# Slot attention in a decoder kernel: weights in pieces, plain copies, sums on another engine, new orders of work

## What was changed

- The weights of the projections are laid out and loaded as four pieces (w, v, k, q), those of the gates as two and those of the convolutions as three. Each has a semaphore of its own, and its load waits for the last use of that piece alone.
- The loop over the heads is written with a hint on its back edge, on each engine.
- Masked copies on VectorE and packing copies on ScalarE walk "by step" (innermost over the blocks) at level 1 only. At levels 2 and 4 on VectorE and at level 2 on ScalarE they now have the plain order, innermost over the elements of a block.
- Of the six level sums of a group, GpSimd did three (distances 1, 2, 4) and VectorE three (8, 16, 32). Now GpSimd does five and VectorE the one of 32.
- The lists of TensorE, VectorE, ScalarE and GpSimd have a new order, and the PSUM banks are given out anew; the operations are otherwise the same.

```diff
-        WA = sb("wa", [128, 2, 512])
+        WA = sb("wa", [128, 4, 2, 128])
...
             @block.tensor
...
                     if before:
-                        pe.wait_ge(turned_a_by_act, m * 6 + 1)
-                        nc.tensor.matmul(PS[3][:, :], WFG[:, 128:256], G1T[:, gq * 1024 + 0:gq * 1024 + 0 + 512], start=True, stop=True).then_inc(gated_a_by_pe, 1)
+                        for c in range(2):
+                            last = nc.tensor.matmul(PS[4][:, :], WA[:, 1, c, :], XT[:, c, gq * 1024 + 512:gq * 1024 + 512 + 512], start=(c == 0), stop=(c == 1))
+                        last.then_inc(projected_b_by_pe, 1)
...
                     if before:
-                        pe.wait_ge(sum_a_by_dve, m * 3 + 3)
+                        pe.wait_ge(sum_a_by_dve, m * 1 + 1)
                         for j in range(4):
-                            last = nc.tensor.transpose(tile(PS[1], j), tile(QKa[:, 0:512], j), IDENT[:, :])
+                            last = nc.tensor.transpose(tile(PS[2], j), tile(QKa[:, 0:512], j), IDENT[:, :])
...
-                with pe.Fori(1, 16) as h:
+                with nc.Fori(1, 16, engines=[pe.engine], hint_back_edge=True) as h:
...
             @block.vector
...
-                        nc.vector.copy_predicated(rights_by_step(QKb[:, 512:1024], 2), packs_by_step(MASKS[:, 1, :].bitcast(I32), 2), packs_by_step(PS[5][:, 0:256], 2)).then_inc(weights_b_by_dve, 1)
+                        nc.vector.copy_predicated(rights(QKb[:, 512:1024], 2), packs(MASKS[:, 1, :].bitcast(I32), 2), packs(PS[7][:, 0:256], 2)).then_inc(weights_b_by_dve, 1)
...
-                        nc.vector.copy_predicated(rights_by_step(QKb[:, 512:1024], 4), packs_by_step(MASKS[:, 2, :].bitcast(I32), 4), packs_by_step(PS[7][:, 0:256], 4)).then_inc(weights_b_by_dve, 1)
+                        nc.vector.copy_predicated(rights(QKb[:, 512:1024], 4), packs(MASKS[:, 2, :].bitcast(I32), 4), packs(PS[6][:, 0:256], 4)).then_inc(weights_b_by_dve, 1)
...
                     if within:
                         if gp == 0:
-                            dve.wait_ge(conv_weights_dma, h * 16 + 16)
+                            dve.wait_ge(conv_v_dma, h * 16 + 16)
...
-                        nc.vector.tensor_tensor(rights(QKa[:, 0:512], 8), rights(QKa[:, 0:512], 8), packs(TMPa[:, 1, :], 8), ALU.add).then_inc(sum_a_by_dve, 1)
...
-                        nc.vector.tensor_tensor(rights(QKa[:, 0:512], 16), rights(QKa[:, 0:512], 16), packs(TMPa[:, 0, :], 16), ALU.add).then_inc(sum_a_by_dve, 1)
...
             @block.scalar
...
-                        nc.scalar.activation(packs_by_step(Gb[:, 1, :], 2), rights_by_step(GWVb[:, 0:512], 2), ACT.Copy).then_inc(packed_b_by_act, 1)
-                        nc.scalar.activation(packs_by_step(Pb[:, 1, :], 2), lefts_by_step(GWVb[:, 512:1024], 2), ACT.Copy).then_inc(packed_b_by_act, 1)
+                        nc.scalar.activation(packs(Gb[:, 1, :], 2), rights(GWVb[:, 0:512], 2), ACT.Copy).then_inc(packed_b_by_act, 1)
+                        nc.scalar.activation(packs(Pb[:, 1, :], 2), lefts(GWVb[:, 512:1024], 2), ACT.Copy).then_inc(packed_b_by_act, 1)
...
             @block.gpsimd
...
+                        pool.wait_ge(level_a_by_dve, m * 6 + 4)
+                        pool.wait_ge(sum_a_by_pool, m * 5 + 3)
+                        nc.gpsimd.tensor_tensor(rights(QKa[:, 0:512], 8), rights(QKa[:, 0:512], 8), packs(TMPa[:, 1, :], 8), ALU.add).then_inc(sum_a_by_pool, 1)
                         pool.wait_ge(wnorm_b_by_dve, m * 1 + 1)
                         nc.gpsimd.tensor_tensor(ssb[:, :], ssb[:, :], NEGHALF[:, :], ALU.pow).then_inc(wnorm_b_by_pool, 1)
+                        pool.wait_ge(level_a_by_dve, m * 6 + 5)
+                        pool.wait_ge(sum_a_by_pool, m * 5 + 4)
+                        nc.gpsimd.tensor_tensor(rights(QKa[:, 0:512], 16), rights(QKa[:, 0:512], 16), packs(TMPa[:, 0, :], 16), ALU.add).then_inc(sum_a_by_pool, 1)
...
             @block.sync
...
                 def load(h, again):
                     if again:
+                        sp.wait_ge(projected_a_by_pe, h * 16 - 3)
+                        sp.wait_ge(projected_b_by_pe, h * 16 - 3)
+                        sp.sem_inc(passed_by_sp, 1)
+                    nc.sync.dma_start(WA[:, 3, :, :].rearrange("p c n -> p (c n)"), io["w_heads"][:, bass.ds(h * 1024 + 768, 256)]).then_inc(proj_w_dma, 16)
...
                         sp.wait_ge(projected_a_by_pe, h * 16)
                         sp.wait_ge(projected_b_by_pe, h * 16)
-                    nc.sync.dma_start(WA[:, :, :].rearrange("p c n -> p (c n)"), io["w_heads"][:, bass.ds(h * 1024, 1024)]).then_inc(proj_weights_dma, 16)
+                        sp.sem_inc(passed_by_sp, 1)
+                    nc.sync.dma_start(WA[:, 0, :, :].rearrange("p c n -> p (c n)"), io["w_heads"][:, bass.ds(h * 1024 + 0, 256)]).then_inc(proj_q_dma, 16)
```

More of the change, by code:

```diff
@@ new lines, in pair @@
+                    if earlier:
+                        pe.wait_ge(sum_b_by_dve, l * 1 + 1)
+                        for j in range(4):
+                            last = nc.tensor.transpose(tile(PS[6], j), tile(QKb[:, 0:512], j), IDENT[:, :])
+                        last.then_inc(softmax_b_by_pe, 1)
+                    if before:
+                        for c in range(2):
+                            last = nc.tensor.matmul(PS[5][:, :], WA[:, 0, c, :], XT[:, c, gq * 1024 + 512:gq * 1024 + 512 + 512], start=(c == 0), stop=(c == 1))
+                        last.then_inc(projected_b_by_pe, 1)
+                        pe.wait_ge(packed_a_by_act, m * 12 + 5)
+                        for e in range(2):
+                            last = nc.tensor.transpose(tile(PS[0][:, 0:256], e), tile(Pa[:, 2, :], e), IDENT[:, :])
+                        last.then_inc(turned_a_by_pe, 1)
@@ L1030, in pair @@
                         for j in range(4):
-                            last = nc.tensor.transpose(tile(PS[5], j), tile(CAb[:, :], j), IDENT[:, :])
+                            last = nc.tensor.transpose(tile(PS[6], j), tile(CAb[:, :], j), IDENT[:, :])
                         last.then_inc(softmax_b_by_pe, 1)
                     if before:
[L1034 to L1039, removed]
+                        pe.wait_ge(conv_b_by_dve, m * 9 + 3)
+                        nc.tensor.matmul(PS[7][:, :], WFG[:, 0:128], F1T[:, gq * 1024 + 512:gq * 1024 + 512 + 512], start=True, stop=True).then_inc(gated_b_by_pe, 1)
+                        pe.wait_ge(turned_a_by_act, m * 6 + 3)
+                        pe.wait_ge(masked_a_by_pool, m * 7 + 4)
                         for e in range(2):
@@ L1045, in pair @@
                         for e in range(2):
-                            last = nc.tensor.matmul(tile(PS[7][:, 0:256], e), tile(Pb[:, 0, :], e), tile(AMb[:, 0, :], e), start=True, stop=True)
+                            last = nc.tensor.matmul(tile(PS[4][:, 0:256], e), tile(Pb[:, 0, :], e), tile(AMb[:, 0, :], e), start=True, stop=True)
                         last.then_inc(weights_b_by_pe, 1)
[L1048 to L1055, removed]
+                    if before:
+                        pe.wait_ge(level_a_by_dve, m * 6 + 1)
+                        for j in range(4):
+                            last = nc.tensor.transpose(tile(PS[3], j), tile(GWVa[:, 1024:1536], j), IDENT[:, :])
+                        last.then_inc(turned_a_by_pe, 1)
+                    if earlier:
+                        pe.wait_ge(reach_b_by_dve, l * 6 + 3)
                         if before:
@@ L1058, in pair @@
                         for e in range(2):
-                            last = nc.tensor.matmul(tile(PS[6][:, 0:256], e), tile(Pb[:, 5, :], e), tile(AMb[:, 5, :], e), start=True, stop=True)
+                            last = nc.tensor.matmul(tile(PS[7][:, 0:256], e), tile(Pb[:, 1, :], e), tile(AMb[:, 1, :], e), start=True, stop=True)
+                        last.then_inc(weights_b_by_pe, 1)
+                        pe.wait_ge(reach_b_by_dve, l * 6 + 4)
+                        for e in range(2):
+                            last = nc.tensor.matmul(tile(PS[6][:, 0:256], e), tile(Pb[:, 2, :], e), tile(AMb[:, 2, :], e), start=True, stop=True)
                         last.then_inc(weights_b_by_pe, 1)
@@ L1106, in pair @@
                         last.then_inc(turned_b_by_pe, 1)
+                        pe.wait_ge(level_a_by_dve, m * 6 + 3)
+                        for e in range(2):
+                            last = nc.tensor.transpose(tile(PS[1][:, 0:256], e), tile(Pa[:, 4, :], e), IDENT[:, :])
+                        last.then_inc(turned_a_by_pe, 1)
                     if earlier:
@@ L1109, in pair @@
                         for j in range(4):
-                            last = nc.tensor.matmul(PS[6][:, j:j + 1], tile(QKb[:, 0:512], j), ones[:, 0:1], start=True, stop=True)
+                            last = nc.tensor.matmul(PS[5][:, j:j + 1], tile(QKb[:, 0:512], j), ones[:, 0:1], start=True, stop=True)
```

(76 more changed lines are left out.)

708 lines of the change are left out of this document (371 added, 337 removed).

## What the kernel has to compute

```python
def step(carry, xs):
    Sk, Sv = carry
    q_t, k_t, v_t, w_t, g_t, b_t = xs
    gt = jnp.exp(g_t)
    bw = b_t[:, :, None] * w_t
    Sk = Sk * gt[:, :, None, :] + k_t[..., :, None] * bw[:, :, None, :]
    Sv = Sv * gt[..., None] + bw[..., None] * v_t[:, :, None, :]
    s = jnp.einsum('bhd,bhdm->bhm', q_t, Sk) * SCALE
    a = jax.nn.softmax(s, axis=-1)
    o_t = jnp.einsum('bhm,bhmd->bhd', a, Sv)
    return ((Sk, Sv), o_t)
```

## The kernel as it stood

| | |
|---|---|
| time, median of three | 5613.56 us |
| profiled execution | 5620.17 us, span 5618.4 us |
| TensorE busy in the span | 5050.7 us, 90% |
| VectorE busy | 4554.9 us, 81% |
| ScalarE busy | 3828.5 us, 68% |
| GpSimd busy | 2072.1 us, 37% |
| mean granted clock of TensorE | 0.973 |

### Profiler output for the unedited kernel

One profiled execution on the slowest core, in us unless ns is written; L12 is line 12 of the kernel. 1 busy time (PEld: TensorE's weight loads), 2 busy tenths in 40 slices (PEclk: granted clock), 3 DMA queues, 4 the chain that ended last, 5 costly groups with the idle time before them and its releaser, 6 DMA issues. The chain is left out here.

```text
span 5618.4 us, 112660 instructions
## 1 busy us (share of the span) xinstructions
PE 5050.7 (90%) x38146; PEld 3709.5 (66%) x38146; DVE 4554.9 (81%) x10528; ACT 3828.5 (68%) x9646; POOL 2072.1 (37%) x2518
## 2 busy tenths in 40 slices
PE   7998998898898988988988988888999989989689
PEld 4666666666666666666666666786866757778466
DVE  4999999999999999999999998688952258878323
ACT  4888888888888888888888887555831534446123
POOL 1444444444444444444444444232113310011422
PEclk9999999999999999999999999889999999999899
DMA  6300000000000000000000000101011364010224
GB/s 191 122 3 7 5 3 7 5 3 7 5 3 7 5 3 6 6 3 6 2 7 6 2 7 1 38 12 31 2 57 65 104 214 133 2 41 16 96 66 160
DMA packets 164355, 205.29 MB, mean 37 GB/s; under 512 B 22907, under 2 KB 149756, under 8 KB 163072
## 3 DMA queue, kind: packets, MB, share of 16 engines
q1 hardware_dynamic: 148016, 159.46, 9.0%
q0 software_dynamic: 12960, 34.63, 1.7%
q10 hardware_dynamic: 2736, 3.09, 0.2%
HBM read 158.33 MB, written 114.16 MB: 49 GB/s over the span
## 5 line engine op out<-in xcount | busy, mean ns | idle before, releaser
L1828 POOL TENSOR_TENSOR gsa_qka<-gsa_qka,gsa_tmpa 128x256 f32<-128x256 f32 x64 | 47.7, 745 | 423.9 <-DVE gsa_tmpa L1396 423.9
L1856 POOL TENSOR_TENSOR gsa_qkb<-gsa_qkb,gsa_tmpb 128x256 f32<-128x256 f32 x64 | 47.6, 744 | 413.0 <-DVE gsa_tmpb L1531 413.0
L1822 POOL TENSOR_TENSOR gsa_qkb<-IDENT,gsa_dcolb 128x512 f32<-128x512 f32 x64 | 74.2, 1159 | 240.2 <-DVE gsa_dcolb L1350 240.2
L1851 POOL TENSOR_TENSOR gsa_qka<-IDENT,gsa_dcola 128x512 f32<-128x512 f32 x64 | 74.3, 1160 | 183.7 <-DVE gsa_dcola L1490 183.7
L465 ACT ACTIVATE ffn0b_sl<-PSA 128x512 f32<-128x512 f32 x40 | 23.9, 598 | 172.8 <-PE PSA L165 172.8
L2318 POOL TENSOR_TENSOR mlstm_rs<-mlstm_wide,mlstm_neghalf 128x16 f32<-128x16 f32 x32 | 93.3, 2915 | 127.8 <-DVE mlstm_wide L2186 127.8
L1866 POOL TENSOR_TENSOR gsa_ssa<-gsa_ssa,gsa_neghalf 128x4 f32<-128x4 f32 x64 | 64.9, 1014 | 189.6 <-DVE gsa_ssa L1575 189.6
L270 DVE TENSOR_TENSOR ffn0b_hidden<-ffn0b_sl,PSA 128x512 f32<-128x512 f32 x40 | 27.5, 687 | 131.4 <-ACT ffn0b_sl L465 131.4
L1081 PE MATMUL PSA<-XT,gsa_wa 128*128 128x512 f32 x256 | 122.9, 603 | 11.6 <-DMA gsa_wa<-in_w_heads 8.8
L1125 PE MATMUL PSA<-gsa_wo,gsa_sgb 128*128 128x256 f32 x512 | 132.1, 405 | 0.0
L538 POOL DMA_INDIRECT results<-ffn1b_Y,ffn1b_XI x71 | 69.6, 980 | 166.7 <-ACT ffn1b_Y L488 161.4
(11 more groups left out here) (803 smaller groups left out, 19735.4 us busy)
## 6 DMA issues: line engine op xcount, KB each, us to landing
pairs<-in_blank SPq DMA_DIRECT2D x2, 35904.0 KB, 125.1
ffn0b_XS<-pairs SPq DMA_DIRECT2D x71, 132.0 KB
ffn1b_XS<-pairs SPq DMA_DIRECT2D x71, 132.0 KB
gsa_wa<-in_w_heads SPq DMA_DIRECT2D x16, 512.0 KB, 3.7
X<-in_x SPq DMA_DIRECT2D x8, 512.0 KB, 7.5
mlstm_CX<-in_ctx SPq DMA_DIRECT2D x32, 128.0 KB, 2.0
ffn0b_WGU<-results SPq DMA_DIRECT2D x8, 512.0 KB, 4.8
ffn0b_WD<-results SPq DMA_DIRECT2D x8, 512.0 KB, 6.0
```

The lines of the kernel that those rows point to most:

```text
L1822: nc.gpsimd.tensor_tensor(tiles(QKb[:, 512:1024]), eyes4(IDENT[:, :]), columns(dcolb[:, :]), ALU.mult).then_inc(diagonal_b_by_pool, 1)
L1851: nc.gpsimd.tensor_tensor(tiles(QKa[:, 512:1024]), eyes4(IDENT[:, :]), columns(dcola[:, :]), ALU.mult).then_inc(diagonal_a_by_pool, 1)
```

## Measured

The edit saved 6.5% of the run time.

The kernel after takes 5248.47 us (median; 5242.96 to 5255.59), the kernel before, run beside it, 5614.43 us. The ratio is 0.9347, with a 95% interval from 0.9337 to 0.9357: 366 us less. The forecast was 5415 us, range 5320 to 5510, so the direction was right, the gain nearly twice the 199 us forecast, and the time outside the range.

The account below looks back on a forecast made before the run. VectorE bounds the slot attention, TensorE close behind: 15.6 us less VectorE work per head, limited by TensorE's 192 us plus idle to about 13.5 us, over sixteen heads about 200 us, some lost outside the loop; 5415 us, range 5320 to 5510.

Parts of the forecast that it names:

- taken off again because TensorE can't follow: Slot attention head: VectorE would lose 15.6 us, but TensorE's 192 us plus idle would leave only about 13.5 us less.
- VectorE bounds the stage: Slot attention, one head of about 213 us: VectorE busy 205.6 us sets the length, TensorE 6% behind at 192.0.
- Four copies save 3.3 us per pair: VectorE's masked copies of levels 2 and 4 would fall from 1304 and 1231 ns to level 16's 446 ns.
- A head can't be shorter than 192 us: Slot attention head: TensorE's busy time of 192 us was taken as the least length, giving about 199 us with idle.
- the idle share stays at 3.5%: Slot attention head: the bounding engine would keep its present idle share of 3.5%, making 192 us about 199.
- mostly inside the 13.5 us: Loop's edge: weights in pieces 1.3 us per head, hint perhaps another microsecond, mostly counted already in the head's 13.5 us.
- Four sums moved to GpSimd: VectorE's level sums, 417 ns each: moving four saves 1.6 us per pair, about 1 us taken back for overlap with GpSimd.
- The new order itself: New lists of the compute engines: given no gain of their own in the sum, named only as a risk of slowing.
- The slower side: GpSimd's longer sums delay TensorE's softmax transposes, 1 us per pair and side, copies gaining nothing: about 5,700 us; chance 0.04.

## Looking back

### Why the forecast had the direction right and the size wrong

The change saves 366 us of 5614. Its main cause is the walk of the masked copies, most of all VectorE's at levels 2 and 4. With the plain copies alone the kernel before went from 5619 to 5434 us, and with the copies by step put back the kernel after went from 5248 to 5457. The whole, from runs that add one part after another (they add up to 371 us, from the 5619 us that the kernel before took beside them): plain copies 185.5 us, the hint on the loop's back edge 49, weights in pieces 28, the new order of the lists with its PSUM banks 89, the moved sums 18 (13 when each run is compared with the kernel before beside it). Half of the gain is the copies.

The forecast took 13.5 us off a head of four pairs, and 23.4 went (212.7 to 189.3 us). By part, in us per head:

| part | forecast | measured |
|---|---|---|
| plain copies | 13.2 | 11.7 |
| loop's edge: hint and pieces | inside the 13.5 | 5.3 |
| new order and banks | 0 | 5.4 |
| four sums moved to GpSimd | 2.4 | 1.0 |
| taken off again because TensorE can't follow | -2.1 | 0 |

**The steps that failed are those that put the new order at nothing and the waits at the loop's edge inside a gain already counted, with TensorE's busy time as the floor under a head.** The first two are 89 and 77.5 us of the 366; the floor by itself took off only 2.1 us per head, some 34 us, but it left the forecast no room for more.

- **VectorE bounds the stage: right.** It was busy 203.6 us per head in a stretch of four heads that gives 212.5 us to each. Ten us less of work on it made the head 11.7 us shorter, with no list changed in order.
- **Four copies save 3.3 us per pair: nearly right.** I took both levels to fall to 446 ns. Level 4 did (428), level 2 stopped at 708 to 729. The copies' durations fell by 2.8 us per pair, VectorE's busy time by 2.5.
- **"A head can't be shorter than 192 us" of TensorE, plus 3.5% idle, so 199 us: wrong.** I read TensorE's busy time as a floor. A head now takes 189.3 us with the same matmuls, and TensorE's busy time is 185.1 us. It moves with the other engines: with nothing changed but the walk of the copies it fell from 191.2 to 187.6 us in the kernel before, and with the copies by step put back it rose from 185.1 to 189.9 in the kernel after. The clock isn't the reason: a head before with the granted clock at 1.00 has the same 192 us. So the durations that the profile gives to the same matmuls are not fixed. Rows of the kernel before, a gate projection of 512 columns (L1034) and a transpose that follows a wait for ScalarE (L1115):

```profile
L1034 PE MATMUL PSA<-F1T,gsa_wfg 128*128 128x512 f32 x32 | 18.2, 652 | 0.0
...
L1115 PE MATMUL PSA<-IDENT,gsa_pa 128*128 128x128 f32 x32 | 7.4, 317 | 8.1 <-ACT gsa_pa L1678 8.1
```

 The same operations in the kernel after:

```profile
L1055 PE MATMUL PSA<-F1T,gsa_wfg 128*128 128x512 f32 x32 | 16.4, 594 | 0.0
...
L1137 PE MATMUL PSA<-IDENT,gsa_pa 128*128 128x128 f32 x32 | 6.1, 273 | 0.0
```

 652 against 594 ns, and 317 against 273. A mean time that differs between identical operations is a sign that the sum of busy time isn't a floor. Why they stretch, and how far below 185 us TensorE could go, wasn't tried. My other allowance, that the idle share stays at 3.5%, failed too: it is now about 2.2% on either engine.
- **The waits at the loop's edge are "mostly inside the 13.5 us": wrong, they came on top.** The step counted VectorE's work against a floor and so left no room for its waits. With the hint and the pieces on top of the plain copies VectorE is exactly as busy (193.5 us per head) and its idle time falls from 7.5 to 2.1 us; the kernel is 77.5 us faster. ScalarE's wait for the convolution weights, 1.3 us per head, was the only one I had from a row, and was the smaller part. The larger was VectorE's 1.8 us per head at the loop's first instruction, where the profile names no releaser, with 2.3 us more in which it waited for ScalarE, held up in the same way. The hint removes both. That it does is measured both ways, 49 us in the old order and 63 in the new. That the time goes into fetching instructions is only argued; the one sign is that the hint takes away 13 and 40 of the packets that load instructions in the two queues.
- **Four sums moved to GpSimd save VectorE 1.6 us per pair, less 1 us because GpSimd slows it: the mechanism was right, the net about half of what I took (0.3 us per pair of the head's length, not 0.6).** With the sums put back on VectorE the kernel after was 18 us slower: 1.35 us per pair saved (four of 0.417 us, each overlapping its neighbour by 0.08), 1.03 us given back by two multiplications that take 931 ns beside GpSimd and 417 without it. The Trainium skill, page "SBUF — State Buffer", section "SBUF: two separate sides", says that a VectorE operation with two SBUF inputs and a GpSimd operation that reads SBUF lock each other out, and that the one that starts first keeps the other waiting for its whole length. The trace agrees for operations of 128x256 elements: 931 against 417 ns on VectorE, and the other way round GpSimd's sum of distance 16 takes 1005 ns, against 728 for that of distance 8, where a VectorE multiplication starts together with it and keeps its 0.41 us. VectorE's convolutions with an operand in PSUM keep their 726 to 740 ns beside GpSimd. The trace doesn't agree for GpSimd's powers of 4 elements, which read SBUF too and beside which VectorE keeps its 0.42 us; the kernel before:

```profile
1049.43 1.91 POOL L1871 TENSOR_TENSOR gsa_r4a<-gsa_r0a,gsa_neghalf 128x4 f32<-128x4 f32 x1
...
1049.72 0.42 DVE L1586 TENSOR_TENSOR gsa_gwva<-gsa_gwva 128x256 f32<-128x256 f32 x1
```

- **The new order itself was worth nothing in my sum: wrong, it was 89 us.** I had the contention in hand (a decay multiplication of 979 ns) and only added to it, instead of asking where the new order puts that operation. The new lists run GpSimd's masks beside VectorE's convolutions, which read PSUM, and the four multiplications of level 8 per pair fall from between 821 and 982 ns to about 416. With the order and its banks alone changed VectorE is busy 6.5 us less per head (193.5 to 187.0), and a head is 5.4 us shorter. The four multiplications are 8.1 us per head by their durations, more than the whole of the fall in busy time. Order and banks were not tried apart.
- **The slower side** was GpSimd's longer chain of sums in front of the softmax transposes (priced at 1 us per pair and side, 128 us, which gives 5740 us rather than 5700). It didn't come: GpSimd is busy 103 of 189 us, and neither VectorE nor TensorE has a wait for it in the rows.

### What to carry to other kernels

The busy time of an engine that isn't the one that bounds the stage is no floor by itself: look for identical operations with different mean times before you use its sum as one. Count waits at a loop's edge apart from the work between, since both lie on the same engine's chain and add. Before work is moved from VectorE to GpSimd, see which of VectorE's operations with two SBUF operands will run beside it; and where the order is free, put GpSimd's work beside operations that read PSUM. Where two operations overlap in a trace, compare starts and ends, not durations alone.

### What the runs showed of the hardware

- A predicated copy of 256 columns from PSUM, float32: innermost step 8 bytes (level 1 by step) 710 to 720 ns, 16 bytes (level 2) 1289 to 1304, 32 bytes (level 4) 1226 to 1231; innermost runs of 2 elements 708 to 729, of 4 elements 428 to 430, of 8 and more 427 to 447. ScalarE's packing copy of level 2: 670 to 702 ns by step, 427 to 444 plain. The Trainium skill, page "Advanced Engine Details and Errata", section "Memory Cachelines", gives lines of 16 bytes in SBUF, with a penalty when each access meets a new one, and lines of 8 bytes in PSUM, where it speaks of matmuls. The durations fit the lines of SBUF (slow from a step of 16 bytes on); a step of 8 bytes, at which each access meets a new line of PSUM, costs no more than runs of 2 elements. That the penalty is this is argued, not shown.
- The operation behind such a copy shows 605 to 630 ns against 416 to 457, but it starts earlier within the copy and ends 0.25 us after it, against 0.25 to 0.35 behind a plain copy.
- At the start of each round of the loop (some 460 operations of VectorE) there is a wait that the profile lays to nothing, 1.8 to 2.3 us on VectorE and 4.8 us on ScalarE in the new order; with the hint it isn't there.
- A float32 operation of VectorE on 256 columns with two SBUF operands takes 412 to 423 ns alone in most rows, and 931 to 982 ns when a GpSimd operation of the same size starts just before it.
